# Causal mask of two attention stages: from a POOL select on the exponentials to a PE addition in PSUM

**Trace summary.** How to read it: one execution, slowest core, us unless ns; L and a number is a source line. 1 busy time by engine, 2 the same in 40 slices (tenths; PEclk the granted TensorE clock), 3 DMA queues, 4 the chain that set the end, 5 groups by cost and what they waited for, 6 DMA issues and landing times.

```text
span 2200.4 us, 32675 instructions
## 1 busy us (share of the span) xinstructions
PE 1790.0 (81%) x10328; PEld 1006.0 (46%) x10329; DVE 1150.1 (52%) x2341; ACT 734.0 (33%) x1396; POOL 495.8 (23%) x840
## 2 busy tenths in 40 slices
PE   6588888888849995774999778779955999987896
PEld 4333333333426664461666436457532443343673
DVE  7688788887412222761222156424277777743343
ACT  2266767767301111111111110112112666641220
POOL 2222222222120003442000140320443122125005
PEclk9599999999969998875999979889976999998998
DMA  3241111114210002001000130123313121001333
GB/s 96 77 127 39 38 38 38 36 32 163 79 49 21 24 24 93 5 2 46 20 23 24 62 119 1 40 94 101 109 37 91 38 38 27 13 3 67 96 94 120
DMA packets 97291, 123.35 MB, mean 56 GB/s; under 512 B 19704, under 2 KB 77976, under 8 KB 96408
## 3 DMA queue, kind: packets, MB, share of 16 engines
q1 hardware_dynamic: 87960, 96.67, 15.1%
q0 software_dynamic: 9216, 25.18, 3.5%
HBM read 78.35 MB, written 42.86 MB: 55 GB/s over the span
## 4 chain that ended last, share of the span: by engine, by line
PE 65%; DVE 17%; POOL 8%; issue 5%; DMA 2%; ACT 1%; SPq 1%; POOLq 0%; DVEq 0%; ACTq 0%
PE psum L1288 12%; PE psum L940 9%; DVE region_a L736 9%; PE psum L1309 6%; PE psum L923 6%; PE psum L887 5%; PE psum L1523 5%; POOL sorted_rows L1172 4%; POOL y_norm L1183 2%; PE psum L322 2%; PE psum L1495 2%; PE psum L1541 2%; PE psum L1542 2%; PE psum L1726 2%; PE psum L1298 1%
## 5 line engine op out<-in xcount | busy, mean ns | idle before, releaser
L736 DVE TENSOR_REDUCE region_a<-psum 128x1 f32<-128x640 f32 (+7 forms) x576 | 525.3, 952 | 89.2 <-PE psum L892 42.4
L824 ACT ACTIVATE region_w<-psum 128x512 f32<-128x512 f32 x864 | 476.4, 600 | 221.8 <-PE psum L923 216.2
L887 PE MATMUL psum<-region_a,y_norm 48*128 48x512 bf16 (+7 forms) x816 | 222.3, 346 | 68.5 <-DVE region_a L736 52.5
L1288 PE MATMUL psum<-region_w,region_a 128*128 x608 | 271.8, 600 | 1.5 <-DVE region_a L1364 1.2
L940 PE MATMUL psum<-region_w,region_a 128*32 128x512 f32 (+3 forms) x2304 | 237.8, 499 | 1.3 <-POOL region_w L638 1.3
L638 POOL TENSOR_SCALAR_AFFINE_SELECT region_w<-region_w 128x512 f32<-128x512 f32 x192 | 122.4, 637 | 492.8 <-ACT region_w L824 485.9
L1183 POOL DMA_INDIRECT y_norm<-result_rows,region_a x64 | 63.0, 985 | 699.7 <-DMA result_rows<-region_a 681.8
L923 PE MATMUL psum<-y_norm,region_a 51*128 51x512 bf16 (+1 forms) x612 | 212.7, 388 | 3.6 <-ACT region_w L824 2.7
L1288 PEld LDWEIGHTS psum<-region_w,region_a 128*128 128x128 f32 x608 | 114.2, 193 | 132.4 <-issue 132.4
L1371 DVE TENSOR_TENSOR region_a<-psum,region_a 128x512 f32<-128x512 f32 x76 | 52.7, 693 | 215.6 <-PE psum L1288 215.6
L275 PE MATMUL psum<-identf,y_norm 128*128 128x128 f32 x256 | 53.8, 385 | 112.6 <-DVE y_norm L234 102.8
(11 more groups left out here) (186 smaller groups left out, 2592.1 us busy)
## 6 DMA issues: line engine op xcount, KB each, us to landing
region_a<-sorted_rows SPq DMA_DIRECT2D x116, 128.0 KB, 2.0
result_rows<-region_a SPq DMA_DIRECT2D x116, 128.0 KB, 1.7
y_norm<-a_q SPq DMA_DIRECT2D x132, 64.0 KB
sorted_rows<-ctx SPq DMA_DIRECT2D x1, 4992.0 KB, 17.2
y_norm<-b_q SPq DMA_DIRECT2D x36, 128.0 KB
region_w<-in_f_wg SPq DMA_DIRECT2D x1, 4096.0 KB, 12.8
region_w<-in_f_wu SPq DMA_DIRECT2D x1, 4096.0 KB, 13.5
region_w<-in_f_wd SPq DMA_DIRECT2D x1, 4096.0 KB, 14.8
```

The lines of the kernel that those rows point to most:

```text
L736: dve.tensor_reduce(dst, src, AX_X, ALU.max, negate=True).then_inc(self.ring_done.sem, 1)
L824: act.activation(self.p[col % P_RING][:, :, i % 4, :], c.bank[ST_BANKS[s % 3]].rearrange("p (h t) -> p h t", h=GQ), ACT.Exp, scale=self.sc ...
L887: mm = pe.matmul(bank[:, 0:n], q, kp[lo_row:hi_row, lo:lo + n], start=True, stop=not diag, skip_group_check=True)
L1288: mm = pe.matmul(bank[:, :], self.yt[:, f, :], w[:, f, bass.ds(own * self.hidden + 512 * half, 512)], start=(f == 0), stop=(f == FT - 1))
```

**Starting point.**

| | before |
|---|---|
| median of 3 runs | 2204.49 us (2202.5 to 2210.95) |
| the profiled execution, its span | 2202.29 us, 2200.4 us |
| busy over the span: PE, VectorE (DVE), ScalarE (ACT), POOL | 1790.0, 1150.1, 734.0, 495.8 us |
| 250 to 350 us (first attention): PE, DVE, ACT, POOL, granted clock | 88.05, 80.36, 70.44, 26.01 us, 1.00 |
| 350 to 450 us (first attention): PE, DVE, ACT, POOL, granted clock | 86.57, 80.64, 69.27, 21.43 us, 1.00 |
| 1800 to 1900 us (second attention): PE, DVE, ACT, POOL, granted clock | 95.04, 73.88, 68.89, 22.72 us, 1.00 |

**Computes.**

```python
qg = q.reshape(b, N_KV_HEADS, N_GROUPS, T, hd)
scores = jnp.einsum('bkgtd,bksd->bkgts', qg, k) / jnp.sqrt(jnp.asarray(hd, x.dtype))
causal = jnp.tril(jnp.ones((T, T), dtype=bool))
scores = jnp.where(causal[None, None, None, :, :], scores, jnp.asarray(-jnp.inf, x.dtype))
attn = jax.nn.softmax(scores, axis=-1)
ctx = jnp.einsum('bkgts,bksd->bkgtd', attn, v)
ctx = ctx.reshape(b, N_HEADS, T, hd).transpose(0, 2, 1, 3).reshape(b, T, d)
return ctx @ Wo + b_out
```

**Patch.** In the diagonal steps PE adds a second matmul to the scores in PSUM: stationary operand `mq` (128 x 128 bf16, 0 where the query may see the key and -1e30 elsewhere), moving operand the bf16 identity repeated for the four heads (512 columns). ACT's exponential of these entries is then 0. POOL's select goes, and with it the semaphore `masked` and the value matmuls' wait for it.

```diff
-            st=len(STEPS) * u, exp=len(STEPS) * u, masked=BT * u, pv=len(COLS) * u, acc_out=2 * u, den=2 * u,
+            st=len(STEPS) * u, exp=len(STEPS) * u, pv=len(COLS) * u, acc_out=2 * u, den=2 * u,
@@ gpsimd
             for s, (i, j, col) in enumerate(STEPS):
-                if i == j:
-
-                    p = self.p[col % P_RING][:, :, i % 4, :]
-                    pool.wait_ge(self.exp.sem, self.exp.at(u * len(STEPS) + (s + 1)))
-                    pool.nop(nofuse=True)
-                    pool.affine_select(p, p, pattern=[[0, GQ], [1, P]],
-                                       channel_multiplier=-1, base=0, compare_op=ALU.is_ge, fill=0.0)\
-                        .then_inc(self.masked.sem, 1)
                 if s == 0 and first:
@@ scores
             mm = pe.matmul(bank[:, :], self.kp[slot][0:self.srows, P * j:P * j + P],
                            self.qp[slot][0:self.srows, :, P * i:P * i + P],
-                           start=True, stop=True)
+                           start=True, stop=(i != j), skip_group_check=True)
+            if i == j:
+
+                mm = pe.matmul(bank.rearrange("p (h t) -> p h t", h=GQ), self.mq, over(c.identb[:, :], 1, GQ),
+                               start=False, stop=True, skip_group_check=True)
             mm.then_inc(self.st.sem, 1)
@@ values
                 pe.wait_ge(self.exp.sem, self.exp.at(u * len(STEPS) + (LAST_STEP[col] + 1)))
-                if j >= 4 * half:
-                    pe.wait_ge(self.masked.sem, self.masked.at(u * BT + (j + 1)))
                 lo = max(j - 4 * half, 0)
```

More of the change, by code:

```diff
@@ L428, in __init__ @@
          self.pads, self.vp_in, self.ring, self.ring_done, self.m_neg, self.m_in0, self.m_in1,
-         self.st, self.exp, self.masked, self.pv, self.acc_out, self.den, self.biased) = \
+         self.st, self.exp, self.pv, self.acc_out, self.den, self.biased) = \
             self.count(c, "attn", w_in=64, wo_in=16 * (5 if self.max_at else 3),
```

**Estimate beforehand.** TensorE was taken to set the pace in both attentions' scoring, VectorE second. Mask columns of 22 and 11 us plus 4 us lost side-by-side running, less 1 to 3 us from POOL, gave +34 us: 2238 us, range 2219 to 2260.

**Effect.** Run time went up by 2.3%.

| | before | after |
|---|---|---|
| median of 8 runs | 2203.87 us (2201.36 to 2212.77) | 2255.7 us (2252.58 to 2261.31) |
| ratio after / before, 95% interval | | 1.0229 (1.021 to 1.0249) |
| span of the profiled execution | 2200.4 us | 2253.8 us |

A forecast was written before the change was run, and what follows sets the result against it.

The forecast's parts named there:

- Taking POOL's select away gives back about 1 us: Both attentions: removing 192 off-path POOL selects, 122.4 us busy, returns about 1 us, and a few more through maxima POOL splits.
- A 512-column mask occupies PE for about 0.22 us, and about three quarters of that reach the end: Masks at 0.23 us each add 29 and 15 us of PE; 22 and 11 us reach the end in first and second attention.
- The sum of 11 us for that attention: Second attention: 64 masks at 0.23 us are 15 us of PE; at share 0.77, 11 us reach the end.
- The shares themselves: PE's part of the chain of waits, 0.74 in the first attention and 0.77 in the second, used to scale added PE time.
- What a mask on all rows does to its neighbours: First attention: a 128-row mask stops scores and maxima's scores running side by side; 0.03 us lost per mask, 4 us.
- The forecast's upper case: Masks break side-by-side running at full price, another 0.2 us each, or later exponentials stall PE's next scores: about 2260 us.
- PE stays at full speed: Both attentions: PE's figures were read at a full granted clock, 87 to 88% busy in the first, 95% in the second.
- The strongest way to the other side: First attention: masks fall into PE's idle 12 to 13 us per 100 us; 2204 us or just under; within 0.5%, chance 0.10.

**Why the forecast had the direction and was too small in its sum.**

The kernel went from 2203.87 to 2255.7 us where 2238 us were forecast, in a range up to 2260 us. The main cause of the +51.8 us is PE time added to two stages where PE sets the pace. In the profiled executions the masks cost about 38 us in the first attention (+2.43 us in each steady unit of 29.35 us) and about 9 us in the second (+1.32 us in each steady unit of 32.06 us). About 11 us more go with a TensorE clock that rose later, mostly at the start of the first attention, and unchanged stages were 5 us shorter. More than half of the steady cost in the first attention (1.38 of 2.43 us) is not the mask's columns. It comes from putting a matmul on all rows among matmuls on halves of the rows: with the same masks on rows 0 to 63 alone the kernel took 2234.86 us, and with masks cut the same way but on 128 rows 2259.43 us.

- **Taking POOL's select away gives back about 1 us: right.** The forecast read this from the value matmuls' wait of 1.3 us for POOL out of 122 us of select. With the select put back beside PE's masks the periods of the steady units were the same to 0.01 us (31.78 and 33.38 us); only the last unit of each attention was longer, by 1.5 us in both together. The rest of POOL's busy time was off the path.
- **A 512-column mask occupies PE for about 0.22 us, and about three quarters of that reach the end: right where the rows do not change.** In the second attention 0.22 us x 0.77 is 0.17 us a mask, and the period grew by 0.165 us a mask. The sum of 11 us for that attention met 10.8 us measured in part by luck, as about 2 us of these go with the later clock. In the first attention, with the masks on 64 rows, 1.05 us per unit are 0.13 us a mask, under 0.22 x 0.74 = 0.16 us; there the maxima's matmuls run beside them. The shares themselves were read a little high. 0.74 and 0.77 are what VectorE's line leaves of the chain, while the matmul lines alone add up to 68% and 75%.
- **What a mask on all rows does to its neighbours, put at 0.03 us a mask or 4 us in all: this is the term that was too small.** The forecast saw that a matmul on 128 rows shuts out both halves, and priced only the lost side-by-side running. It had no term for what the change of rows costs by itself. After the change a mask starts 0.32 us after the scores, and the next matmul on half of the rows 0.32 us after the mask, against 0.22 us on each side in the second attention. That is 0.10 us before every mask and 0.10 us behind five in eight, 0.16 us a mask. The trace of the kernel before already had the figure: there a matmul on 128 rows followed 51-row scores after 0.32 us in the first attention, and 99-row scores after 0.22 us in the second. Moving the masks to rows 0 to 63 took 1.38 us off a unit, 0.17 us a mask or 22 us over 16 units in place of 4 us. By estimate 0.12 us of the 0.17 us are the changes of rows and 0.05 us the side-by-side running; no run parts the two. The forecast's upper case, 0.2 us of PE more a mask and about 2260 us, had the size right and put all of it on the side-by-side running. The Trainium skill, page TensorEngine Tiling (Array Packing), section Key Properties, says that changing the tiling mode, and not just the tile, drains TensorE. By that rule the 64-row neighbours and the 128-row mask are two modes; the trace agrees, with 0.10 us at a change.
- **PE stays at full speed: this missed too, at the start.** The forecast took the granted clock of 1.00 for the whole of both attentions and left out the first units, which begin at 0.50. After the change the clock stayed at 0.50 until about 136 us in place of about 107 us. The stretch from the first exponential to the end of the first unit took 64.0 us in place of 50.5 us, and about 9.5 us of that is the clock's part by estimate. With the first unit masked by POOL the profiled execution had the clock up at about 105 us and the stretch took 52.1 us. One profile each, and times of that kernel from 2241.86 to 2252.45 us, make it likely and no more that the masks delay the clock. The second attention's later clock (0.55 over its first 10 us, 0.95 before) has another cause, which stays open: it was at 0.50 with that first unit masked by POOL, and at 0.96 with all of PE's masks and POOL's select together.
- **The strongest way to the other side, masks hidden in PE's waits for VectorE: did not happen.** Between 350 and 450 us PE stood idle for 13 us before, and the masks of the 3.4 units in 100 us (27 masks at 0.38 us, 10 us) would have found room there. They did not fall into the waits: VectorE's share of the chain stayed at about 26%, and the masks took 6.0% of their own. VectorE's maxima waited 143.4 us in place of 89.2 us over the span, most of it for PE's matmuls. That fits masks which hold up the maxima's matmuls behind them in PE's fixed order, and VectorE with them.

The unchanged stages between the attentions gave 5.2 us back, from 1124.0 us to 1118.8 us between the last exponential of the one and the first of the other. They vary by themselves: the same stretch took 1118.8 to 1124.3 us in the six profiled executions, and 1124.3 us was a kernel with all of PE's masks. That part says nothing of the change.

**What to carry to other kernels.**

Before work goes from an idle engine to PE, ask which engine's share the chain of waits holds in that stage: 122 us of POOL were worth 1.5 us there, and 192 small matmuls in their place made the kernel 52 us slower. Price an added matmul by the distance between starts, times PE's share of the chain, and look at its rows against those of its neighbours: among matmuls that run side by side on row halves, try it on one half too, even as two instructions. A period between marks that recur in every unit shows such a cost to 0.02 us, where runs scatter by several.

**What the hardware showed unexpectedly.**

- Going from matmuls on 64 or fewer rows to one on 128 and back cost 0.10 us each way at full clock: starts 0.32 us apart, against 0.22 us for 512 columns without the change.
- The granted clock of the same stage rose to full speed at about 107 us or at about 136 us, likely by what the first unit held; the later rise went with about 9.5 us by estimate. With the first unit's masks on 64 rows it rose at about 124 us.
- Two mask matmuls of 256 columns in one half follow each other after 0.11 us while a matmul of 512 columns runs in the other half.
